# A slot-attention decoder on one core: gate biases laid in PSUM by ScalarE, slots blended on GpSimd, inverse roots in four groups

## The chip, the core and the metric

The kernel runs on one core of a Trainium2 chip. The metric is the device time of one execution in microseconds; lower is better. Three runs of the kernel before took 504.4, 504.52 and 506.17 us, median 504.52 us. The engines are PE (TensorE; PEld is its weight load), DVE (VectorE), ACT (ScalarE), POOL (GpSimd) and SP (SyncE, which here only issues DMAs).

## The reference

One decoder layer on x (8 sequences of 256 tokens, 128 channels): masked self-attention over 16 heads with a normalisation; then three rounds of slot attention against a second input, which is where the change lies; then a mixture of eight experts. Cut to the middle part:

```python
Pn = rmsnorm(P, input_norm_w); k_proj = Pn @ Wk.T; v_proj = Pn @ Wv.T
for _ in range(3):                                   # NUM_ITERS
    sn = rmsnorm(slots, slot_norm_w)                 # slots * rsqrt(mean(slots^2) + eps) * w
    q_proj = sn @ Wq.T
    scores = einsum('bkd,bmd->bkm', q_proj, k_proj) * D ** -0.5
    attn = softmax(scores, axis=-2)                  # over the slots k
    attn = attn / (sum(attn, axis=-1) + eps)
    updates = einsum('bkm,bmd->bkd', attn, v_proj)
    gx = updates @ wih.T + bih                       # 384 columns: r, z, n
    gh = slots @ whh.T + bhh
    r = sigmoid(xr + hr); z = sigmoid(xz + hz); n = tanh(xn + r * hn)
    slots = (1 - z) * n + z * slots                  # = (slots - n) * z + n
```

## The kernel before

**Tiling.** The slots `h` are 2048 rows of 128 channels, held as 16 tiles of 128 rows by 128 columns in float32. One *block* is one of the eight sequences: 256 rows, two tiles. Three rounds times eight sequences make 24 blocks (`BLOCKS`), n = 0 to 23. A block of a later round needs only its own sequence's slots from eight blocks before.

**The software pipeline.** There is no scheduler. Every engine has a function `step(n, k)` written by hand, and runs the steps in order; within one step it works on several blocks, each at another stage. The middle 16 steps are a loop of two turns with eight steps each, those before and behind it are written out. An engine starts an instruction only when the one ahead of it has started and its semaphores are reached, so a wait holds back all that stands behind it on that engine. In step k:

- PE: `turn_updates(k)` (L739), `score_slots(k+2)` (L720), `update_slots(k+1)` (L731), `turn_slots(k+3)` (L711, L713), `gates(k)`. The gates of block n fill two PSUM banks (4 and 5 for an even n, 6 and 7 for an odd one), one for each tile, each with three matmuls that add up: `ones_b` by `bias` (L748, 128x512 in bfloat16, which lays the biases), updates by `w_ih` (L749), slots by `w_hh` (L750).
- ACT: `keep_updates(k)` (L1516, waits for PE's turned updates, and PE's gates of the same block wait for it), `half_tanh(k-1)` (L1521, waits for the gates), `new_tanh(k-1)` (L1526, waits for DVE), `exponents(k+2)` (L1510, twice), `keep_turned(k+3)` (L1502), and for n < 16 `squares(k-1)` (L1532, twice, waits `h_ready`, that is for the blend).
- DVE: `candidate(k-1)` (L1122, L1123, wait for `half_tanh`), `maxima(k+2)` (L1099), `blend(k-1)` (L1131 to L1133, wait for `new_tanh`, and end in `h_ready`), `scale_updates(k+1)` (L1113 to L1115), `scale_values(k+2)` (L1105, L1106), a piece of `slot_scale` (the inverse root of the mean square by two or three Newton steps, small instructions L900 to L906), `normalise_slots(k+4)` (L1092). In the last round `second_stats` adds the statistics of the next normalisation.
- POOL: idle in the first two rounds; in the last it adds the residual to finished slots (`second_sum`, L435) and normalises half of the tiles (L441).

**The groups of `slot_scale`.** The 16 inverse roots of a round come in three groups, tiles 0 to 5, 6 to 11 and 12 to 15; each group's 12 small instructions stand in two halves, in the steps in which block n-1 has j = 2 and 3, 5 and 6, 7 and 0.

**Ahead of the pipeline** PE runs 20 warming matmuls (L498) while DVE forms the first inverse roots.

Of the kernel before, what the change touches and what calls it, by code (L numbers as in the profile page):

```python
# [11 lines left out]
ALU = mybir.AluOpType  # L12
# [3 lines left out]
P = 128  # L16
B8 = 8
# [8 lines left out]
ITERS = 3  # L26
# [12 lines left out]
def build(nc, x, ctx_in, ln_scale, ln_bias, qkv_w, out_w, Wq, Wk, Wv, wih, whh, bih, bhh,  # L39
          slot_w, input_w, w_g, c_fc, c_proj, out):  # L40
    with ExitStack() as ctx:
# [147 lines left out]
        def carve(pool, n):  # L189
# [10 lines left out]
        sn = carve(pool_k, 512).rearrange("p (r t d) -> p r t d", r=2, t=2)  # L200
        tmp = carve(pool_k, 256).rearrange("p (t d) -> p t d", t=2)
        tmp2 = carve(pool_k, 256).rearrange("p (t d) -> p t d", t=2)
        sq_out = carve(pool_k, 8 * D)

        hot_lo = sb("hot_lo", [P, QN, P], BF16)
# [10 lines left out]
        ld_w = [sem(f"ld_w{i}") for i in range(3)]  # L216
        pool_link = sem("pool_link")
        biases = sem("biases")
        ones_ready = sem("ones_ready")
# [18 lines left out]
            "x1_ready", "x1T_full", "x1T_free", "h0_full", "h0_free", "x1n_ready"))  # L238

        (sn_ready, t12_full, snh_ready, sB_full, negmax, exB, vr_ready, u_full, upd_ready, t3_full, updT_ready,  # L240
         g_full, sq_ready, rz_ready, npre_ready, new_ready, h_ready) = (sem(n) for n in (
# [58 lines left out]
        LAST_BANKS = (6, 7, 0, 1, 2)  # L300
        BLOCKS = ITERS * B8

        @block.sync
# [59 lines left out]
        def _(pool):  # L363
# [62 lines left out]
            for j in range(4):  # L426
                pool.wait_ge(h0_free, j + 1)
                pool.tensor_copy(quarter(x1n, j), quarter(h, j)).then_inc(x1n_ready, 1)


            def second_sum(b):
# [62 lines left out]
        def _(pe):  # L494
# [240 lines left out]
            def turn_updates(n, b):  # L735
# [4 lines left out]
                last.then_inc(t3_full, 1)  # L740

            def gates(n, b):

                pe.wait_ge(updT_ready, n + 1)
                wait(pe, npre_ready, n - 1)
                for t in range(2):
                    bank = ps[:, 4 + 2 * (b % 2) + t, :]
                    pe.matmul(bank, ones_b[:, :], bias[:, :], start=True, stop=False)  # L748
                    pe.matmul(bank[:, 0:3 * D], updT[:, b % 2, t * P:(t + 1) * P], w_ih[:, :], start=False, stop=False)  # L749
                    last = pe.matmul(bank[:, D:4 * D], snh[:, b % 4, 256 + t * P:256 + (t + 1) * P], w_hh[:, :],  # L750
                                     start=False, stop=True)
                last.then_inc(g_full, 1)
# [14 lines left out]
            pe.wait_ge(biases, 1)  # L767
            pe.wait_ge(h0_free, 4)
            for k in range(-3, 3):
                step(k, k)  # L770
# [117 lines left out]
        def _(dve):  # L888
# [246 lines left out]
            def step(n, k, base):  # L1135
                if 0 <= k - 1:
                    candidate(n - 1, (k - 1) % 8, base)
                if 0 <= k + 2 < BLOCKS:
                    maxima(n + 2, (k + 2) % 8)
                if k == 1:  # L1140

                    dve.wait_ge(x1n_ready, 4)
                if 0 <= k - 1:
                    blend(n - 1, (k - 1) % 8, base)
                if 0 <= k + 1 < BLOCKS:
                    scale_updates(n + 1, (k + 1) % 8, base)
                if 0 <= k + 2 < BLOCKS:
                    scale_values(n + 2, (k + 2) % 8, base)

                j = (k - 1) % 8  # L1150
                if 0 <= k - 1 < BLOCKS - 8 and j in (2, 3, 5, 6, 7):
                    group = (0, 6) if j < 5 else (6, 12) if j < 7 else (12, 16)
                    if j in (2, 5, 7):

                        dve.wait_ge(sq_ready, n)
                    slot_scale(*group, base, j in (2, 5, 7), j in (3, 6))
                if j == 0 and 8 <= k - 1 <= BLOCKS - 8:
                    slot_scale(12, 16, base, False, True)
                if 0 <= k + 4 < BLOCKS:
                    normalise_slots(n + 4, (k + 4) % 8)  # L1160
                if isinstance(n, int) and n >= BLOCKS - 5:
                    second_stats(n)
# [42 lines left out]
            done = links[0]  # L1205
            PER_IT = 8 * (2 + 2 + 1 + 1) + 3 * 12
            with dve.Fori(0, ITERS - 1) as it:
# [158 lines left out]
        def _(act):  # L1366
# [151 lines left out]
            def half_tanh(n, b):  # L1518
# [3 lines left out]
                               ).then_inc(rz_ready, 1)  # L1522

            def new_tanh(n, b):
                act.wait_ge(npre_ready, n + 1)
                act.activation(new[:, b % 2, :, :], new[:, b % 2, :, :], ACT.Tanh).then_inc(new_ready, 1)  # L1526
# [9 lines left out]
            def step(n, k):  # L1536
                if 0 <= k < BLOCKS:
                    keep_updates(n, k % 8)
                if 0 <= k - 1:
                    half_tanh(n - 1, (k - 1) % 8)  # L1540
                if 0 <= k - 1:
                    new_tanh(n - 1, (k - 1) % 8)
                if 0 <= k + 2 < BLOCKS:
                    exponents(n + 2, (k + 2) % 8)
                if 0 <= k + 3 < BLOCKS:
                    keep_turned(n + 3, (k + 3) % 8)
                if 0 <= k - 1 < BLOCKS - 8:
                    squares(n - 1, (k - 1) % 8)

            for k in range(-3, 3):  # L1550
                step(k, k)
# [68 lines left out]
```

## Time and profile before

| | |
|---|---|
| median of three runs | 504.52 us |
| the profiled execution | 504.44 us, its span 502.5 us |
| PE busy | 416.4 us (83% of the span) |
| DVE busy | 327.5 us (65%) |
| ACT busy | 223.9 us (45%) |
| POOL busy | 140.2 us (28%) |

The slot-attention pipeline takes about 200 to 345 us of the span. The page's second part cuts the span into 40 slices of 12.6 us; a digit is the busy share in tenths, and PEclk is the TensorE clock that was granted, in tenths of full speed (9 stands for 90% or more):

```profile
PE   4769999999999997799999999975775999889200
DVE  5545776676798947568898898988883342223154
ACT  3778766666645332455665666431200323322001
POOL 4559100000030001000000000141047777777641
PEclk9999999999999997999999999997657999988755
```

Slices 16 to 27, counted from 0, are the slot attention. Engine rows are shares of time in which something ran; a busy PE is not PE at its peak.

### The profile page before, as it was taken

How to read it: one execution, taken by the hardware profiler on the slowest of the kernel's cores; microseconds unless marked ns; L12 is line 12 of the kernel's file. 1: busy time of each engine (PE TensorE's matmuls, PEld its weight loads, DVE VectorE, ACT ScalarE, POOL GpSimd, SP SyncE). 2: the span in 40 equal slices, each digit the busy share in tenths (PEclk: the TensorE clock that was granted, in tenths of full speed). 3: DMA queues.
4: the chain of work that ended last, by engine and by line, in shares of the span. 5: the costliest groups of instructions: out<-in, count | busy, mean ns of one | idle time of the engine just before them, and what ended most of it. 6: DMA issues, size and time to landing. Idle time of an engine off the chain costs nothing.

```text
span 502.5 us, 12916 instructions
## 1 busy us (share of the span) xinstructions
PE 416.4 (83%) x5141; PEld 324.9 (65%) x5153; DVE 327.5 (65%) x1040; ACT 223.9 (45%) x523; POOL 140.2 (28%) x173
## 2 busy tenths in 40 slices
PE   4769999999999997799999999975775999889200
PEld 1447787887887783577777777744334999788200
DVE  5545776676798947568898898988883342223154
ACT  3778766666645332455665666431200323322001
POOL 4559100000030001000000000141047777777641
PEclk9999999999999997999999999997657999988755
DMA  6750000000000300000000000001102344431162
GB/s 186 197 168 3 3 4 4 3 3 4 3 5 5 79 10 1 1 1 0 3 1 0 0 0 1 0 2 42 42 12 47 92 99 120 106 94 54 52 167 84
DMA packets 27265, 21.29 MB, mean 42 GB/s; under 512 B 3014, under 2 KB 23628, under 8 KB 27212
## 3 DMA queue, kind: packets, MB, share of 16 engines
q1 hardware_dynamic: 21964, 14.24, 10.0%
q0 software_dynamic: 2560, 5.25, 4.1%
q10 hardware_dynamic: 2688, 1.05, 0.9%
q8 instruction: 39, 0.64, 0.5%
q14 instruction: 14, 0.11, 0.1%
HBM read 13.71 MB, written 6.82 MB: 41 GB/s over the span
## 4 chain that ended last, share of the span: by engine, by line
PE 45%; DVE 20%; POOL 16%; issue 7%; ACT 7%; DMA 3%; SPq 1%; ACTq 0%; DVEq 0%; POOLq 0%
POOL pool_x L456 8%; POOL results L467 8%; PE ps L749 5%; PE ps L750 5%; PE ps L589 4%; PE ps L720 4%; PE ps L517 4%; PE ps L731 3%; PE ps L576 3%; PE ps L519 3%; PE ps L518 3%; PE ps L560 3%; DMA xg<-results 2%; PE ps L787 1%; DVE hot_lo L1273 1%
## 5 line engine op out<-in xcount | busy, mean ns | idle before, releaser
L1575 ACT ACTIVATE hT<-ps 128x640 f32<-128x640 f32 x32 | 22.6, 705 | 76.5 <-PE ps L519 76.2
L456 POOL DMA_INDIRECT pool_x<-x_rows,t_src x40 | 40.2, 1006 | 17.8 <-issue 11.9
L467 POOL DMA_INDIRECT results<-pool_a,t_dst x40 | 39.1, 978 | 12.2 <-issue 12.2
L435 POOL TENSOR_TENSOR wqkv<-wqkv,pool_x 128x256 f32<-128x256 f32 x7 | 5.0, 723 | 132.6 <-DVE wqkv L1133 132.6
L859 PE MATMUL ps<-cpr,hT 128*128 128x128 f32 x280 | 36.0, 293 | 4.8 <-DVE pool_a L1321 4.8
L749 PE MATMUL ps<-w_ih,pool_k 128*128 128x384 f32 x96 | 38.8, 486 | 1.3 <-ACT pool_k L1516 0.7
L750 PE MATMUL ps<-w_hh,pool_a 128*128 128x384 f32 x96 | 38.8, 486 | 0.0
L859 PEld LDWEIGHTS ps<-cpr,hT 128*128 128x128 f32 x280 | 35.0, 208 | 5.6 <-DVE pool_a L1321 5.6
L589 PE MATMUL ps<-wo,ctxT 128*128 128x128 f32 x256 | 32.6, 280 | 0.7 <-DVE ctxT L971 0.7
L498 PE MATMUL ps<-ones_b 128*128 128x512 bf16 x86 | 27.6, 487 | 5.8 <-DMA xg<-in_x 5.8
L517 PE MATMUL ps<-lnT_hi,w_hi 128*128 128x512 f32 x64 | 28.4, 444 | 3.9 <-DVE lnT_lo L933 1.7
L589 PEld LDWEIGHTS ps<-wo,ctxT 128*128 128x128 f32 x256 | 29.8, 191 | 2.2 <-issue 1.1
L576 PEld LDWEIGHTS ps<-pt,pool_v 32*64 32x64 f32 x2048 | 23.7, 130 | 10.7 <-issue 10.4
L1404 ACT ACTIVATE pc<-sc 128x512 f32<-128x512 f32 x16 | 10.1, 631 | 42.4 <-DVE sc L952 42.4
L424 POOL TENSOR_TENSOR ctx_t<-ctx_t,c_r 128x512 f32<-128x512 f32 x4 | 4.5, 1150 | 86.5 <-DVE c_rt L993 86.5
L576 PE MATMUL ps<-pt,pool_v 32*64 32x32 f32 x2048 | 26.9, 224 | 1.2 <-issue 1.2
L720 PE MATMUL ps<-pool_a,pool_x 128*128 128x256 f32 x96 | 25.0, 383 | 2.7 <-ACT pool_a L1502 2.6
L1321 DVE TENSOR_TENSOR pool_a<-ps,t_wt 128x640 f32<-128x640 f32 x7 | 5.8, 825 | 31.8 <-DMA results<-pool_a,t_dst 22.6
L1510 ACT ACTIVATE pool_k<-ps,n_mx 128x256 f32<-128x256 f32 x48 | 22.3, 470 | 9.3 <-DVE n_mx L1099 9.3
L750 PEld LDWEIGHTS ps<-w_hh,pool_a 128*128 128x128 f32 x96 | 18.2, 190 | 12.7
L731 PEld LDWEIGHTS ps<-pool_k 128*128 128x128 f32 x192 | 25.1, 191 | 1.5 <-DVE pool_k L1106 0.3
L731 PE MATMUL ps<-pool_k 128*128 128x129 f32 x192 | 25.4, 275 | 0.1
(267 smaller groups left out, 1065.2 us busy)
## 6 DMA issues: line engine op xcount, KB each, us to landing
results<-zeros SPq DMA_DIRECT2D x4, 512.0 KB, 4.6
cfc<-in_L_ffn_c_fc SPq DMA_DIRECT2D x8, 256.0 KB, 2.8
cpr<-in_L_ffn_c_proj SPq DMA_DIRECT2D x8, 256.0 KB, 3.8
wqkv<-in_L_attn_qkv_kernel SPq DMA_DIRECT2D x6, 256.0 KB, 4.1
xg<-in_x SPq DMA_DIRECT2D x16, 64.0 KB, 2.7
x_rows<-pool_v SPq DMA_DIRECT2D x2, 512.0 KB, 3.2
xg<-results SPq DMA_DIRECT2D x4, 256.0 KB, 5.8
ctx_t<-results ACTq DMA_DIRECT2D x4, 256.0 KB, 6.3
```

The costliest lines, as they stand in the source:

```text
L456: pool.indirect_dma_start(xe[:, c, :], None, x2_rows[:, :], bass.IndirectOffsetOnAxis(t_src[:, c:c + 1], 0)).then_inc(ld_xe[e], 16)
L467: pool.indirect_dma_start(results[:, :], bass.IndirectOffsetOnAxis(t_dst[:, c:c + 1], 0), eo[:, r, j, :], None).then_inc(returned[r], 16)
L498: pe.matmul(ps[:, bank, :], ones_b[:, :], ones_b[:, :].unsqueeze(1).to_broadcast([P, 4, P]), start=True, stop=True)
L517: pe.matmul(bank, lhs_hi, rhs_hi, start=True, stop=False)
L576: last = pe.matmul(ps[DH * z:DH * z + DH, 2 + q, 256 + QB * hp:256 + QB * hp + QB], v[rows, m % GL, hd * DH:(hd + 1) * DH], pt[rows, m % 2 ...
L589: last = pe.matmul(ps[:, 7, 0:P], ctxT[:, hp, :], wo[:, hp, :], start=(hp == 0), stop=(hp == HP - 1))
L720: last = pe.matmul(ps[:, 1, m * 256:(m + 1) * 256], kq[:, (2 * b + m) * P:(2 * b + m + 1) * P], snh[:, b % 4, 0:256], start=True, stop=True)
L731: last = pe.matmul(ps[:, 2, t * 256:t * 256 + D + 1], e_m[:, b % 2, m, t * P:(t + 1) * P], vr[:, b % 2, m, :], start=(m == 0), stop=(m == 1))
L749: pe.matmul(bank[:, 0:3 * D], updT[:, b % 2, t * P:(t + 1) * P], w_ih[:, :], start=False, stop=False)
L750: last = pe.matmul(bank[:, D:4 * D], snh[:, b % 4, 256 + t * P:256 + (t + 1) * P], w_hh[:, :], start=False, stop=True)
L859: last = pe.matmul(ps[:, 6 + bank, col:col + P], hT[:, r, f, j * P:(j + 1) * P], cpr[:, r, f, :], start=(f == 0), stop=(f == FC - 1))
L1575: act.activation(hT[:, r, f, :].rearrange("p (b n) -> p b n", b=2), ps[:, b0:b0 + 2, 0:CAP // 2], ACT.Gelu).then_inc(gelu_done, 1)
```

## The change

Three edits, all in the slot-attention pipeline.

1. *Biases by ACT.* The two bias matmuls of each block go. PE lays the biases once into banks 4 to 7 (`seed_banks`, four matmuls ahead of the pipeline), ACT keeps a copy in SBUF (`bias_all`), and from block 2 on ACT copies it, 128x1024, into the block's two banks (`seed_gates(k+1)`, between `keep_turned` and `squares`); the matmuls of the gates add to what lies there. PE's gates wait for `seeded` where they waited for `npre_ready`.
2. *Blend on POOL.* For blocks 0 to 17 POOL blends, with four instructions of 128x256: h - n, then z = 0.5 t + 0.5, then the product, then the sum, which raises `h_ready`. Blocks 18 to 23 (`LATE` = 18) stay with DVE's three.
3. *Inverse roots in four groups* of four tiles, each in two halves: the first in the steps in which block n-1 has an even j, the second in the following step. They wait for one block less of `squares` than before.

```diff
@@ -199,8 +199,11 @@
+        tmp3 = carve(pool_k, 256).rearrange("p (t d) -> p t d", t=2)
+        z_part = carve(pool_k, 256).rearrange("p (t d) -> p t d", t=2)
+        bias_all = carve(pool_k, 4 * D)
...
+        LATE = BLOCKS - B8 + 2
...
+
+            def blend(n, b):
+
+                pool.wait_ge(new_ready, n + 1)
+                hb = h[:, 2 * b:2 * b + 2, :]
+                nb = new[:, b % 2, :, :]
+                pool.tensor_tensor(tmp3, hb, nb, ALU.subtract).then_inc(blend_link, 1)
+                pool.tensor_scalar(z_part, trz[:, b % 2, :, D:2 * D], 0.5, 0.5, ALU.mult, ALU.add).then_inc(blend_link, 1)
+                pool.wait_ge(blend_link, 3 * n + 2)
+                pool.tensor_tensor(tmp3, tmp3, z_part, ALU.mult).then_inc(blend_link, 1)
+                pool.wait_ge(blend_link, 3 * n + 3)
+                pool.tensor_tensor(hb, tmp3, nb, ALU.add).then_inc(h_ready, 1)
+                pool.wait_ge(h_ready, n + 1)
+
+            for n in range(2):
+                blend(n, n % 8)
+            with pool.Fori(0, ITERS - 1) as it:
+                for n in range(2, 10):
+                    blend(8 * it + n, n % 8)
 
             def second_sum(b):
 
...
+            def seed_banks():
+
+                for bank in range(4, 8):
+                    last = pe.matmul(ps[:, bank, :], ones_b[:, :], bias[:, :], start=True, stop=True)
+                last.then_inc(bias_full, 1)
+
             def gates(n, b):
 
                 pe.wait_ge(updT_ready, n + 1)
-                wait(pe, npre_ready, n - 1)
+                if isinstance(n, int) and n < 2:
+                    pe.wait_ge(bias_kept, 1)
+                else:
+                    pe.wait_ge(seeded, n - 1)
                 for t in range(2):
                     bank = ps[:, 4 + 2 * (b % 2) + t, :]
-                    pe.matmul(bank, ones_b[:, :], bias[:, :], start=True, stop=False)
-                    pe.matmul(bank[:, 0:3 * D], updT[:, b % 2, t * P:(t + 1) * P], w_ih[:, :], start=False, stop=False)
+                    pe.matmul(bank[:, 0:3 * D], updT[:, b % 2, t * P:(t + 1) * P], w_ih[:, :], start=False, stop=False,
+                              skip_group_check=True)
                     last = pe.matmul(bank[:, D:4 * D], snh[:, b % 4, 256 + t * P:256 + (t + 1) * P], w_hh[:, :],
-                                     start=False, stop=True)
+                                     start=False, stop=True, skip_group_check=True)
                 last.then_inc(g_full, 1)
 
             def step(n, k):
...
             pe.wait_ge(h0_free, 4)
+            seed_banks()
...
                     maxima(n + 2, (k + 2) % 8)
-                if k == 1:
-
-                    dve.wait_ge(x1n_ready, 4)
-                if 0 <= k - 1:
+                if k - 1 >= LATE:
+                    if k - 1 == LATE:
+                        dve.wait_ge(h_ready, LATE)
                     blend(n - 1, (k - 1) % 8, base)
                 if 0 <= k + 1 < BLOCKS:
                     scale_updates(n + 1, (k + 1) % 8, base)
...
-                if 0 <= k - 1 < BLOCKS - 8 and j in (2, 3, 5, 6, 7):
-                    group = (0, 6) if j < 5 else (6, 12) if j < 7 else (12, 16)
-                    if j in (2, 5, 7):
-
-                        dve.wait_ge(sq_ready, n)
-                    slot_scale(*group, base, j in (2, 5, 7), j in (3, 6))
-                if j == 0 and 8 <= k - 1 <= BLOCKS - 8:
-                    slot_scale(12, 16, base, False, True)
+                if 2 <= k - 1 <= LATE - 1:
+                    t0 = 4 * ((j // 2 - 1) % 4)
+                    if j % 2 == 0:
+
+                        dve.wait_ge(sq_ready, n - 1)
+                    slot_scale(t0, t0 + 4, base, j % 2 == 0, j % 2 == 1)
                 if 0 <= k + 4 < BLOCKS:
                     normalise_slots(n + 4, (k + 4) % 8)
                 if isinstance(n, int) and n >= BLOCKS - 5:
...
-            PER_IT = 8 * (2 + 2 + 1 + 1) + 3 * 12
+            PER_IT = 8 * (2 + 1 + 1) + 4 * 12
...
+            def seed_gates(n, b):
+
+                act.wait_ge(npre_ready, n - 1)
+                act.activation(ps[:, 4 + 2 * (b % 2):6 + 2 * (b % 2), :],
+                               bias_all[:, :].unsqueeze(1).to_broadcast([P, 2, 4 * D]), ACT.Copy).then_inc(seeded, 1)
+
...
                     exponents(n + 2, (k + 2) % 8)
                 if 0 <= k + 3 < BLOCKS:
                     keep_turned(n + 3, (k + 3) % 8)
+                if 2 <= k + 1 < BLOCKS:
+                    seed_gates(n + 1, (k + 1) % 8)
                 if 0 <= k - 1 < BLOCKS - 8:
                     squares(n - 1, (k - 1) % 8)
 
+            act.wait_ge(bias_full, 1)
+            act.activation(bias_all, ps[:, 4, :], ACT.Copy).then_inc(bias_kept, 1)
```

**ACT, one step in the loop.** Its row of instructions before; `ps` is PSUM, `pool_k` holds the small tiles of the pipeline, `sq` the sums of squares:

```order
L1516 ACTIVATE pool_k<-ps 128x256 [waits t3_full]
L1521 ACTIVATE pool_k<-ps 128x512 [waits h_ready,g_full]
L1526 ACTIVATE pool_k<-pool_k 128x256 [waits npre_ready]
L1510 ACTIVATE pool_k,den<-ps,n_mx 128x256 [waits vr_ready,u_full,negmax]
L1510 ACTIVATE pool_k,den<-ps,n_mx 128x256
L1501 REGISTER_ALU
L1502 ACTIVATE pool_a<-ps 128x512 [waits t12_full]
L1532 ACTIVATE pool_k,sq<-wqkv 128x128 [waits h_ready]
L1532 ACTIVATE pool_k,sq<-wqkv 128x128
```

and the same step now (L1548 is what L1516 was, L1553 is L1521, L1564 is L1526, L1542 is L1510, L1534 is L1502, L1570 is L1532):

```order
L1548 ACTIVATE pool_k<-ps 128x256 [waits t3_full]
L1553 ACTIVATE pool_k<-ps 128x512 [waits h_ready,g_full]
L1564 ACTIVATE pool_k<-pool_k 128x256 [waits npre_ready]
L1542 ACTIVATE pool_k,den<-ps,n_mx 128x256 [waits vr_ready,u_full,negmax]
L1542 ACTIVATE pool_k,den<-ps,n_mx 128x256
L1533 REGISTER_ALU
L1534 ACTIVATE pool_a<-ps 128x512 [waits t12_full]
L1559 ACTIVATE ps<-pool_k 128x1024 [waits npre_ready]
L1570 ACTIVATE pool_k,sq<-wqkv 128x128 [waits h_ready]
L1570 ACTIVATE pool_k,sq<-wqkv 128x128
```

One instruction, L1559, has come in ahead of the squares. The squares' wait has the same name and value, but it is now POOL that raises `h_ready`.

**POOL, one block in the loop,** where before there was nothing between the copies of the first slots and the last round's sums:

```order
L442 TENSOR_TENSOR pool_k<-wqkv,pool_k 128x256 [waits new_ready]
L443 TENSOR_SCALAR pool_k<-pool_k 128x256
L444 ISA
L445 TENSOR_TENSOR pool_k<-pool_k 128x256 [waits blend_link]
L446 REGISTER_ALU
L447 TENSOR_TENSOR wqkv<-pool_k 128x256 [waits blend_link]
L439 REGISTER_ALU [waits h_ready]
```

`new_ready` is raised by ACT's `new_tanh`; `wqkv` holds the slots `h`. The block's four instructions follow on each other.

**DVE, from the candidate's second instruction to the values,** before:

```order
L1123 SCALAR_TENSOR_TENSOR pool_k<-pool_k,ps 128x256 [waits dve_link]
L1097 REGISTER_ALU
L1099 TENSOR_REDUCE n_mx<-ps 128x2 [waits exB,sB_full]
L1131 TENSOR_TENSOR pool_k<-wqkv,pool_k 128x256 [waits new_ready]
L895 REGISTER_ALU
L1132 SCALAR_TENSOR_TENSOR pool_k<-pool_k 128x256 [waits dve_link]
L895 REGISTER_ALU
L1133 SCALAR_TENSOR_TENSOR wqkv<-pool_k 128x256 [waits dve_link]
L1113 TENSOR_SCALAR r_sum<-ps 128x2 [waits t3_full,u_full]
```

and now, up to the first of the small instructions of `slot_scale` (L1141 is what L1106 was, and L939 what L904 was):

```order
L1158 SCALAR_TENSOR_TENSOR pool_k<-pool_k,ps 128x256 [waits dve_link]
L1132 REGISTER_ALU
L1134 TENSOR_REDUCE n_mx<-ps 128x2 [waits exB,sB_full]
L1148 TENSOR_SCALAR r_sum<-ps 128x2 [waits t3_full,u_full]
L930 REGISTER_ALU
L1149 RECIPROCAL r_sum<-r_sum 128x2 [waits dve_link]
L930 REGISTER_ALU
L1150 TENSOR_TENSOR pool_k<-ps,r_sum 128x256 [waits dve_link]
L1140 RECIPROCAL pool_k<-den 128x2 [waits u_full,exB]
L930 REGISTER_ALU
L1141 TENSOR_TENSOR pool_k<-pool_x,pool_k 128x2x128 [waits dve_link]
L939 TENSOR_TENSOR rt<-r_h 128x4
```

The three instructions of the blend and their wait for `new_ready` are gone from DVE, and the updates follow at once on the maxima.

## Rows read from the trace of the kernel before

**Rows 1.** Stretches: length, then busy us of each engine, granted clock, DMA share.

```profile
core 0: us, PE busy (x) PEld busy (x) DVE busy (x) ACT busy (x) POOL busy (x), PEclk, DMA share, GB/s
199.00:201.00 2.00, 2.00 (x11) 0.86 (x10) 1.77 (x8) 0.00 (x0) 0.00 (x0) 1.00 0.00 0
214.81:301.60 86.79, 86.37 (x441) 64.94 (x448) 75.26 (x254) 54.01 (x193) 0.00 (x0) 1.00 0.00 1
301.60:317.87 16.27, 16.22 (x84) 12.18 (x84) 14.26 (x46) 9.55 (x32) 2.13 (x3) 1.00 0.00 1
317.87:345.41 27.54, 20.09 (x92) 13.03 (x92) 23.39 (x93) 8.69 (x24) 9.12 (x12) 0.99 0.07 19
```

**Rows 2.** Waits, 214.81 to 301.60: total us, times, longest.

```profile
ACT pool_k L1516 <- PE ps L739: 16.6, 17, 2.3
ACT pool_k L1526 <- DVE pool_k L1123: 15.5, 16, 1.1
ACT pool_k L1510 <- DVE n_mx L1099: 3.0, 16, 0.2
```

**Rows 3.** Timeline of ACT, starts of L1516: start us, us, engine, line, tiles.

```profile
214.81 0.38 ACT L1516 ACTIVATE pool_k<-ps 128x256 f32<-128x256 f32 x1 [2.32 <-PE ps L739]
...
301.60 0.39 ACT L1516 ACTIVATE pool_k<-ps 128x256 f32<-128x256 f32 x1 [0.89 <-PE ps L739]
...
317.87 0.39 ACT L1516 ACTIVATE pool_k<-ps 128x256 f32<-128x256 f32 x1 [1.50 <-PE ps L739]
```

**Rows 4.** Timeline of one steady step, 270 to 282 us, all engines.

```profile
271.05 0.38 PE L748 MATMUL ps<-bias,ones_b 128*128 128x512 bf16 x1
...
271.26 0.81 PE L749 MATMUL ps<-w_ih,pool_k 128*128 128x384 f32 x2
...
274.48 0.38 ACT L1516 ACTIVATE pool_k<-ps 128x256 f32<-128x256 f32 x1 [0.92 <-PE ps L739]
...
274.76 0.59 ACT L1521 ACTIVATE pool_k<-ps 128x512 f32<-128x512 f32 x1
...
275.42 0.41 DVE L1122 SCALAR_TENSOR_TENSOR pool_k<-pool_k,ps 128x256 f32<-128x256 f32 x1
...
276.32 0.42 ACT L1526 ACTIVATE pool_k<-pool_k 128x256 f32<-128x256 f32 x1 [0.97 <-DVE pool_k L1123]
...
276.81 0.42 DVE L1131 TENSOR_TENSOR pool_k<-wqkv,pool_k 128x256 f32<-128x256 f32 x1
...
276.92 0.47 ACT L1510 ACTIVATE pool_k<-ps,n_mx 128x256 f32<-128x256 f32 x1 [0.19 <-DVE n_mx L1099]
...
277.84 0.59 ACT L1502 ACTIVATE pool_a<-ps 128x512 f32<-128x512 f32 x1
...
278.32 0.32 ACT L1532 ACTIVATE pool_k<-wqkv 128x128 f32<-128x128 f32 x1
...
278.81 0.20 ACT L1532 ACTIVATION_READ_ACCUMULATOR pool_k<-wqkv 128x1 f32 x1
...
278.98 0.43 DVE L1106 TENSOR_TENSOR pool_k<-pool_x,pool_k 128x256 f32<-128x256 f32 x1
```

**Rows 5.** Groups of instructions on POOL, by form: busy us, mean ns.

```profile
L441 POOL TENSOR_SCALAR pool_v<-wqkv,mv,rs 128x128 f32<-128x128 f32 x8 | 6.3, 791 | 2.4 <-DVE rt L1192 2.4
L435 POOL TENSOR_TENSOR wqkv<-wqkv,pool_x 128x256 f32<-128x256 f32 x7 | 5.0, 723 | 132.6 <-DVE wqkv L1133 132.6
L428 POOL COPY pool_x<-wqkv 128x512 f32<-128x512 f32 x4 | 2.4, 611 | 51.3 <-ACT wqkv L1496 51.3
L412 POOL TENSOR_SCALAR b_part<-b_cut,ident 3x512 f32<-3x512 bf16 x1 | 1.6, 1572 | 0.1
L407 POOL COPY b_sum<-b_rows 3x128 f32<-3x128 f32 x1 | 0.3, 281 | 0.1
```

**Rows 6.** Timeline where POOL and DVE work at once, 314.5 to 347 us.

```profile
316.16 1.41 POOL L435 TENSOR_TENSOR wqkv<-wqkv,pool_x 128x256 f32<-128x256 f32 x2 [4.66 <-DVE wqkv L1133]
...
316.92 0.93 DVE L1106 TENSOR_TENSOR pool_k<-pool_x,pool_k 128x256 f32<-128x256 f32 x1
```

**Rows 7.** Instructions of line 424: duration ns min/median/max, first and last start.

```profile
L424 POOL TENSOR_TENSOR ctx_t<-ctx_t,c_r x4: 1035/1040/1488, 138.4 to 141.8; 128x512 f32<-128x512 f32 x4
```

More of the change, by code:

```diff
@@ L217, in build @@
         pool_link = sem("pool_link")
+        blend_link = sem("blend_link")
         biases = sem("biases")
@@ L238, in build @@
             "x1_ready", "x1T_full", "x1T_free", "h0_full", "h0_free", "x1n_ready"))
+        bias_full, bias_kept, seeded = sem("bias_full"), sem("bias_kept"), sem("seeded")
         (sn_ready, t12_full, snh_ready, sB_full, negmax, exB, vr_ready, u_full, upd_ready, t3_full, updT_ready,
```

## The prediction

> **What bounds the kernel now.** I read the stretches first, then the waits, then one step in the timeline. In the stretch from 214.81 to 301.60 us PE is busy for 86.37 of 86.79 us at the full clock, DVE for 75.26, ACT for 54.01, POOL for none [rows 1]. Its ends are the starts of L1516 in steps 1 and 17, so it holds 16 steps, and a step takes 86.79 / 16 = 5.42 us [rows 1, 3]. The waits say the same: in these steps ACT waits for PE's turned updates (L739), 16.6 us in 17 times [rows 2]. So PE bounds steps 1 to 19; from 301.60 to 317.87 there are three more at 5.42 us [rows 3], PE still full (16.22 of 16.27 us). From 317.87 on PE is busy for 20.09 of 27.54 us and DVE for 23.39 [rows 1]: the last steps are DVE's.
>
> Under PE lies a chain that the change makes longer, and I take its times from one steady step, counted from the start of L1516 at 274.48 us [rows 4]. L1521 starts at 0.28, DVE's L1122 at 0.94, `new_tanh` (L1526) runs from 1.84 to 2.26, the exponents start at 2.44, `keep_turned` (L1502) at 3.36, the squares (L1532) at 3.84. They end at 4.53; a next instruction of ACT could start at 4.42, since ACT starts one about 0.1 us before the end of the one ahead (L1502 ends at 278.43, L1532 starts at 278.32). The next L1516 starts at 5.42. ACT therefore has 1.00 us to spare in a step, and only that.
>
> **The change, part by part.** The profiled execution took 504.44 us, 0.08 below the median of 504.52; I add to 504.44.
>
> *Bias matmuls removed.* L748 starts at 271.05 and L749 behind it at 271.26: 0.21 us each, two a block [rows 4]. PE's step falls from 5.42 to 5.00 us. In step 0, 0.42 us are won outright.
>
> *Banks laid once.* Four such matmuls, 0.84 us, stand ahead of the first block. PE is busy for all of 199 to 201 us with its warming row [rows 1], when the first slots become ready, so I charge the whole: +0.84. ACT's copy of one bank (a 128x512, 0.59 as L1502 [rows 4]) lies beside PE's first transposes.
>
> *Seeds on ACT.* The trace has no 128x1024 on ACT. From 256 columns (0.38) to 512 (0.59) a column costs 0.21 / 256 us [rows 4]; 1024 take 0.59 + 2 x 0.21 = 1.01, and 0.90 from start to start. The bounds are 0.59 (if the broadcast source cost nothing more than L1502) and 1.18 (twice it). With 0.90 the squares can start at 3.84 + 0.90 = 4.74, and the next L1516 at 4.74 + 0.58 = 5.32. So ACT alone makes a step of 5.32 where PE could do 5.00: three quarters of what PE gives back is taken here, while blocks have squares.
>
> *Blend off DVE.* Three instructions of 0.42 us each, as L1131 [rows 4], with the gaps between them about 1.4 us a step less, on a DVE that is not what the step waits for (75.26 of 86.79 us busy [rows 1], and no wait of length on it in these steps beside `new_tanh`'s [rows 2], which is the candidate's and stays): nothing by itself. The updates are formed earlier, which PE, full as it was, does not need.
>
> *Blend on POOL.* Here the step is decided. ACT's squares of the same block wait for `h_ready`, and behind them in ACT's queue stand `keep_updates` of the next block, which PE's gates wait for, and `half_tanh`, for which the next candidate, the next `new_tanh` and so POOL's next blend wait. That closes a ring: new_tanh, blend, squares, L1516, L1521, candidate, new_tanh. Nothing of it runs ahead, so a step cannot be shorter than the ring. The three two-input instructions are of the form of L435, 128x256, 0.72 us each [rows 5]. The fourth is a tensor-scalar with two operations on 256 columns, which the trace does not have. L441, two operations on 128 columns, takes 0.79, and L412, one operation on 512 columns, 1.57 [rows 5]; on the line between them 256 columns are 0.79 + 0.78 / 3 = 1.05 us. Lower bound: a plain copy, 0.28 at 128 and 0.61 at 512 columns [rows 5], 0.39 at 256. Upper bound: twice L441, 1.58. I take 1.05, the operation's own rows. Handovers are 0.07 each (L1521 ends at 275.35, DVE starts at 275.42 [rows 4]); there are four. Blend: 3 x 0.72 + 1.05 + 4 x 0.07 = 3.49 us. The squares start at 2.26 + 3.49 = 5.75, well behind the seed's end at 4.74, and the step is 5.75 + 0.58 = 6.33.
>
> *POOL and DVE at once.* L1106 takes 0.43 alone [rows 4] and 0.93 when it starts at 316.92, beside the second of POOL's two instructions, which ends at 317.57 [rows 6]: it stood until about then. The other way round, POOL's L424 takes 1.04 three times and 1.49 once [rows 7]. In the new step the values (L1106) are due at about 3.6 (the exponents are through when L1502 starts, at 3.36, and a small reciprocal stands between), in the middle of the tensor-scalar, which runs from 3.12 to 4.17. They wait for its end and run before the product, which costs the ring 0.43 less the handover, 0.37 us. Bounds: 0, and 0.7 if one of the small instructions of the inverse roots gets in before the sum as well. Step: 6.33 + 0.37 = 6.70 us. DVE has then some 3.7 us of work in it (75.26 / 16 = 4.70, less 1.4, plus 0.3 for the fourth group), so its own delays are hidden.
> The Trainium skill ("SBUF — State Buffer", section "Who interferes with whom") says that a DVE instruction with two SBUF inputs and a GpSimd instruction that reads SBUF exclude each other, the second fully blocked. By that rule this term cannot be nil in any step in which they meet. The trace agrees, with 0.93 for 0.43 and 1.49 for 1.04 [rows 6, 7].
>
> *Inverse roots.* Twelve more small DVE instructions in eight steps, hidden; their wait allows the squares to be a block later, and the slots of block n+4 are due on PE only a step later.
>
> *Behind the ring.* Block 16 has no squares, so steps 17 to 19 run at PE's 5.00: -3 x 0.42 = -1.26. From 317.87 on DVE sets the pace with the same instructions: nothing.
>
> **Sum:** 504.44 + 0.84 - 0.42 + 16 x (6.70 - 5.42) - 1.26 = 504.44 - 0.84 + 20.48 = 524.1 us.
>
> **The rivals.**
> *Cheap tensor-scalar.* The same ring, with the fourth instruction at the copy's price: step 6.33 - 0.66 = 5.67 without contention, 6.04 with it. 504.44 - 0.84 + 16 x 0.25 = 507.6, or with 0.62, 513.5 us. For it: it has one input and constants, where L441 and L412 read scalars from memory. Against it: L441 costs more for half the columns than L435 with two inputs.
> The Trainium skill ("GPSIMD Engine Reference", section 4.1) sends elementwise work to VectorE, GpSimd being about twice as slow with two inputs and roughly at line rate with one. The first half agrees with 0.72 here against DVE's 0.42 [rows 4, 5]; the second would give this rival's 513.5.
>
> *Dearer ring.* Tensor-scalar at 1.58 and contention at 0.37 to 0.7: step 7.23 to 7.56, 532.6 to 537.8 us. For it: L441 doubled is the only f32 row with two operations.
>
> *The blend is hidden, faster.* If `h_ready` came before the seed ends, at 4.74, the step would be ACT's 5.32: 504.44 - 0.84 - 1.6 = 502.0. If the seed were short too, as L1502, PE's 5.00 would hold: 504.44 - 0.84 - 16 x 0.42 = 496.9. The point is a blend of 4.74 - 2.26 = 2.48 us, and three L435 with the handovers are 2.44 already, which leaves 0.04 for the fourth instruction. DVE's blend would pass; POOL's hardly.
>
> *The clock.* With PE busy for 5.0 of 6.7 us it might be granted less. From 317.87 on it was busy for 73% and kept 0.99 [rows 1]. At the half level its 10 us would be the step: 504.44 - 0.84 + 16 x 4.6 = 577 us.
>
> **How the numbers follow.** Forecast (step 6.4 to 7.1, 519 to 530 us) 0.55; cheap tensor-scalar 0.23; dearer ring 0.13; clock 0.02; hidden 0.04; and 0.03 for something between hidden and cheap that ends near no change. What this kernel can tell from no change is 0.5%, 2.5 us, so 502.0 to 507.0 is the same. Faster 0.04, same 0.03, slower 0.93. The range leaves out the cheap case without contention and most of the dearer one: 511 to 533.
>
> **What would show it.** Right: ACT waits some 1 us for POOL before each L1532 of blocks 0 to 15 and no longer for L739; starts of L1516 6.7 us apart in 16 steps; a tensor-scalar of about 1.05 on POOL; PE busy for about 75% there at clock 1.00; L1106 or POOL's product longer than 0.43 or 0.72; steps 17 to 19 at 5.00. Wrong: starts 5.3 apart with no wait for POOL (the seed bounds), or 5.67 to 6.0 (the tensor-scalar was a copy's price), or DVE waited for ahead of `new_tanh` because its blocked instructions ran into the next step, which would lengthen the ring from the other side.

## The result and the profile after

The changed kernel takes 510.71 us (median of four runs, 509.97 to 512.6) beside 504.46 us for the kernel before on the same chip: a ratio of 1.0117, with a 95% interval of 1.0072 to 1.0161. It is slower by about 6 us. The forecast was slower, 524.1 us with a range of 511 to 533: the sign came true, the forecast growth was three times the measured one, and the median lies 0.3 us below the range. The step that came, 5.70 us, is close to that of the first rival, the cheap tensor-scalar without contention (5.67); the time of 507.6 worked out from it is 3 us too low, chiefly because that sum has the ring hold 16 steps, where it holds 18, and counts on a gain behind it. The profiled execution took 510.51 us, its span 508.4.

The page of the changed kernel, first part and slices (compare the table and the slices shown ahead of the prediction):

```profile
span 508.4 us, 12959 instructions
...
PE 410.7 (81%) x5109; PEld 318.7 (63%) x5109; DVE 330.0 (65%) x1010; ACT 244.2 (48%) x546; POOL 187.5 (37%) x245
...
PE   4969999999999978898998999875854999988100
...
ACT  2778666666554432467777777642110232322001
POOL 4459000000120000044544454242047777777741
PEclk9999999999999997999999999997678999989655
```

POOL, which stood still in slices 16 to 24 (counted from 0), is now about half busy from slice 17 on, and PE is no longer full. The granted clock keeps its full level there, 1.00 in the stretches below.

Beyond the line numbers given with the change: L1559 is the seed, L1157 and L1158 are the candidate, L1119 and L935 to L941 the small instructions of `slot_scale`, L1127 is `normalise_slots`, L736 PE's transpose of what it forms, L764 PE's turned updates; L442, L443, L445, L447 are POOL's subtraction, z, product and sum. The stretches that answer to [rows 1], cut at starts of L1548; columns as there:

```profile
215.29:317.91 102.62, 94.86 (x478) 69.72 (x477) 86.50 (x254) 77.21 (x234) 47.48 (x73) 1.00 0.00 1
317.91:323.24 5.33, 4.14 (x19) 2.54 (x19) 4.99 (x16) 3.69 (x11) 1.50 (x3) 1.00 0.00 0
```

The first stretch holds steps 1 to 18. A step takes 102.62 / 18 = 5.70 us, where it took 5.42; PE is busy for 92% of it. The waits in it, total us, times, longest, to set beside [rows 2]:

```profile
ACT pool_k L1564 <- DVE pool_k L1158: 16.1, 17, 1.0
...
PE ps L736 <- DVE pool_k L1127: 6.9, 14, 0.6
...
ACT pool_k L1570 <- POOL wqkv L447: 4.5, 16, 0.3
...
ACT pool_k L1548 <- PE ps L764: 1.9, 1, 1.9
```

ACT's wait for PE is gone but for the first time, and the squares wait for POOL's sum in every step, 0.28 us each. That is the new link. One step in the timeline, to set beside [rows 4]:

```profile
300.84 0.36 ACT L1548 ACTIVATE pool_k<-ps 128x256 f32<-128x256 f32 x1
...
302.17 0.42 DVE L1158 SCALAR_TENSOR_TENSOR pool_k<-pool_k,ps 128x256 f32<-128x256 f32 x1
...
302.62 0.42 ACT L1564 ACTIVATE pool_k<-pool_k 128x256 f32<-128x256 f32 x1 [0.94 <-DVE pool_k L1158]
...
303.12 0.73 POOL L442 TENSOR_TENSOR pool_k<-wqkv,pool_k 128x256 f32<-128x256 f32 x1 [2.91 <-ACT pool_k L1564]
...
303.81 0.40 POOL L443 TENSOR_SCALAR pool_k<-pool_k 128x256 f32<-128x256 f32 x1
...
304.30 0.73 POOL L445 TENSOR_TENSOR pool_k<-pool_k 128x256 f32<-128x256 f32 x1
304.48 0.83 DVE L1141 TENSOR_TENSOR pool_k<-pool_x,pool_k 128x256 f32<-128x256 f32 x1
...
304.62 1.03 ACT L1559 ACTIVATE ps<-pool_k 128x1024 f32<-128x1024 f32 x1
...
305.11 0.79 POOL L447 TENSOR_TENSOR wqkv<-pool_k 128x256 f32<-128x256 f32 x1
305.23 0.68 DVE L939 TENSOR_TENSOR rt<-r_h 128x4 f32<-128x4 f32 x1
...
305.93 0.31 ACT L1570 ACTIVATE pool_k<-wqkv 128x128 f32<-128x128 f32 x1 [0.28 <-POOL wqkv L447]
...
306.53 0.36 ACT L1548 ACTIVATE pool_k<-ps 128x256 f32<-128x256 f32 x1
```

Read it as the ring of the prediction: keep_updates at 300.84, `new_tanh` ends at 303.04, POOL's four instructions run from 303.12 to 305.90, the squares start at 305.93 and the next keep_updates at 306.53. From the end of `new_tanh` to the squares are 2.89 us. The seed (1.03 us) ends at 305.65, ahead of POOL's sum. And twice DVE is held up by POOL: L1141 takes 0.83 instead of 0.43 and ends 0.28 us behind POOL's product (305.31 and 305.03), L939 takes 0.68 instead of 0.16 and ends with POOL's sum. No semaphore joins these instructions. The recorded expectations call this the *port*, and so does the text below.

**Where the 5.9 us of span came from.** Step 1 starts at 215.29 instead of 214.81: +0.48, the four seeding matmuls less the bias matmuls of block 0. The 18 steps: 102.62 for 97.64 (214.81 to 312.45), +4.98. From there to the start of the last `new_tanh`: 32.99 for 32.54, +0.45. Together 5.91; behind it nothing differs.

### The profile page after: what moved, and what is told of

It reads as the page before. It is cut to its first block, busy times and chain, and to the rows that moved or that the text cites. A ratio compares the mean times of both kernels' runs of the same rounds, so it can differ in the third digit from the quotient of the medians.

```text
span 508.4 us, 12959 instructions
## 1 busy us (share of the span) xinstructions
PE 410.7 (81%) x5109; PEld 318.7 (63%) x5109; DVE 330.0 (65%) x1010; ACT 244.2 (48%) x546; POOL 187.5 (37%) x245
## 3 DMA queue, kind: packets, MB, share of 16 engines
q10 hardware_dynamic: 2688, 1.05, 0.9%
## 4 chain that ended last, share of the span: by engine, by line
PE 25%; POOL 25%; DVE 21%; issue 16%; ACT 8%; DMA 2%; SPq 1%; POOLq 0%; ACTq 0%; DVEq 0%
POOL pool_x L481 8%; POOL results L492 8%; PE ps L614 4%; PE ps L542 4%; PE ps L601 3%; PE ps L544 3%; PE ps L543 3%; POOL wqkv L447 3%; PE ps L585 2%; POOL pool_k L445 2%; POOL pool_k L442 2%; DMA xg<-results 1%; PE ps L822 1%; DVE hot_lo L1305 1%; POOL pool_k L443 1%
## 5 line engine op out<-in xcount | busy, mean ns | idle before, releaser
L442 POOL TENSOR_TENSOR pool_k<-wqkv,pool_k 128x256 f32<-128x256 f32 x18 | 13.1, 727 | 70.7 <-ACT pool_k L1564 70.7
L894 PE MATMUL ps<-cpr,hT 128*128 128x128 f32 x280 | 34.4, 285 | 4.9 <-DVE pool_a L1353 4.9
L894 PEld LDWEIGHTS ps<-cpr,hT 128*128 128x128 f32 x280 | 33.4, 200 | 5.7 <-DVE pool_a L1353 5.6
L601 PEld LDWEIGHTS ps<-pt,pool_v 32*64 32x64 f32 x2048 | 23.7, 130 | 10.4 <-issue 10.2
L1542 ACT ACTIVATE pool_k<-ps,n_mx 128x256 f32<-128x256 f32 x48 | 22.3, 469 | 9.4 <-DVE n_mx L1134 9.4
L1564 ACT ACTIVATE pool_k<-pool_k 128x256 f32<-128x256 f32 x24 | 10.0, 416 | 32.4 <-DVE pool_k L1158 32.4
```

Source lines behind the costliest of these rows:

```text
L442: pool.tensor_tensor(tmp3, hb, nb, ALU.subtract).then_inc(blend_link, 1)
L601: last = pe.matmul(ps[DH * z:DH * z + DH, 2 + q, 256 + QB * hp:256 + QB * hp + QB], v[rows, m % GL, hd * DH:(hd + 1) * DH], pt[rows, m % 2 ...
L894: last = pe.matmul(ps[:, 6 + bank, col:col + P], hT[:, r, f, j * P:(j + 1) * P], cpr[:, r, f, :], start=(f == 0), stop=(f == FC - 1))
```

## The experiments

Each was timed beside the kernel before, whose median was 505.68 us for e1 to e4, 506.07 for e5 to e8 and 505.06 for e9 to e11; the intervals are those of the ratio. e8, e9 and e10 have one time each. A *step* is the distance between starts of `keep_updates`. None of them leaves out work of the kernel; e8, e9 and e10 form z by another instruction.

**e1: the seeds alone**, on the kernel before.

```diff
+            seed_banks()
-                    pe.matmul(bank, ones_b[:, :], bias[:, :], start=True, stop=False)
+                if 2 <= k + 1 < BLOCKS:
+                    seed_gates(n + 1, (k + 1) % 8)
```

> The kernel before with the first edit alone: ACT seeds the gate banks, DVE blends, three groups. Ring theory (the step is as long as the ring through POOL's blend and the squares' wait, and without POOL in it ACT's own work sets it): starts of keep_updates 5.3 us apart in 18 steps where before 5.42, no wait for POOL, about 503 us. Seed theory (the 1.03 us instruction on ACT is what made the step 5.70): 5.7 apart and about 510 us. Port theory (DVE and POOL block each other, and DVE's late instructions made the step): 5.3, about 503 us, since POOL does nothing here.

Measured: 508.56 us, ratio 1.0079 (1.0048 to 1.0109). Slower, which only the seed theory had said, and not by its mechanism: no step takes 5.7. Of steps 1 to 18 six take 6.12 or 6.13 us and the others 5.33 to 5.51. Its waits name the cause, over 216 to 307 us (L1544 is `new_tanh`, L1135 the candidate, L1096 the first small instruction, L1550 the squares):

```profile
ACT pool_k L1544 <- DVE pool_k L1135: 19.6, 16, 1.7
...
DVE var L1096 <- ACT pool_k L1550: 3.5, 6, 0.6
```

Six times DVE's first instruction of `slot_scale` waits 0.6 us for ACT's squares, which the seed has pushed back; DVE is late, and ACT then waits up to 1.7 us for the candidate. The 5.33 of the other steps is what the prediction had worked out for ACT with a seed (5.32).

**e7: seeds and four groups**, DVE blends. To e1 is added:

```diff
-                        dve.wait_ge(sq_ready, n)
-                    slot_scale(*group, base, j in (2, 5, 7), j in (3, 6))
+                        dve.wait_ge(sq_ready, n - 1)
+                    slot_scale(t0, t0 + 4, base, j % 2 == 0, j % 2 == 1)
```

> The seeds of ACT and the four groups, DVE blends, squares at the end of ACT's step. With the seeds alone the steps in which slot_scale waits for squares of the block just blended took 6.1 us, the others 5.33 to 5.44. Squares-wait theory (the seed puts the squares later, and three groups wait for the newest block; four groups wait for one block less): no 6.1 any more, all steps 5.4, about 505 us. If something else made those steps long: some stay at 6.1 and the time at 508.

Measured: 506.04 us, ratio 1.0006 (0.9976 to 1.0036); no step of 6.1 is left, most take 5.41 to 5.44 and three 5.61 to 5.69. So the third edit is what makes the first bearable. Its two parts, the groups of four and the wait for one block less of squares, were not tried apart; the wait is the likely one, as e1's rows name it. The gain of 0.1 us a step is gone all the same: with six small instructions in every step DVE is busy for 50.65 of the 55 us from 245 to 300 and waits for no other engine.

**e11: four groups alone**, on the kernel before.

> The kernel before with the third edit alone: four groups, waiting for one block less of squares; DVE blends, PE lays the biases. DVE-capacity theory (with six small instructions in every step DVE needs 5.43, the same as PE): 5.43 a step, no change, 505 to 506 us beside a kernel before of about 506. If the small instructions were free: the same. If DVE now bounds above PE: 5.5 a step and 1 to 2 us more.

Measured: 505.94 us, ratio 1.0008 (0.9978 to 1.0037), 5.42 or 5.43 in nearly every step. No effect by itself. PE bounds there (busy for all of 245 to 300 us).

**e2: blend on POOL without seeds.** The changed kernel with L748's matmuls back and `seed_gates` gone.

> The changed kernel with PE's bias matmuls back and no seeds: POOL blends, four groups. Ring theory: the seed ends ahead of the blend and is not in the ring, so 5.70 a step as in the changed kernel, about 510 us (0.5 less at the start). Seed theory: 5.42 a step, 504.5 us. Port theory: 5.7, about 510 us.

Measured: 512.05 us, ratio 1.0107 (1.0064 to 1.015), steps of 5.69. The seeds are out of the ring: with them or without, a step is as long. The seed theory falls, since ACT has 1.03 us less to do in each step here. The squares (here L1553) simply wait longer for POOL's sum (L446), 1.2 us in each step:

```profile
ACT pool_k L1553 <- POOL wqkv L446: 21.5, 18, 1.3
```

**e3: z ahead of the wait.** POOL forms z as soon as the first tanh is through, and waits for `new_tanh` behind it. The wait is carried by a tiny instruction, and the rest of the blend stays.

```diff
+                pool.wait_ge(rz_ready, n + 1)
+                pool.tensor_tensor(gate_c[:, :], zeros[:, 0:1], zeros[:, 1:2], ALU.add)
+                pool.tensor_scalar(z_part, trz[:, b % 2, :, D:2 * D], 0.5, 0.5, ALU.mult, ALU.add).then_inc(blend_link, 1)
                 pool.wait_ge(new_ready, n + 1)
                 pool.tensor_tensor(tmp3, hb, nb, ALU.subtract).then_inc(blend_link, 1)
-                pool.tensor_scalar(z_part, ...)
```

> The changed kernel with POOL's tensor-scalar (0.40 us, 0.49 from start to start) ahead of the wait for new_tanh, held by a tiny POOL instruction that waits for the first tanh. Same work, ring shorter by 0.49. Ring theory: 5.21 from the ring, but ACT's own work with the seed is 5.32, so 5.3 a step, squares wait for POOL little or not: 510.7 - 18 x 0.38 = about 504 us. Seed theory: unchanged 5.7, 510.7 us. Port theory: POOL is as busy as before and meets DVE at other places; 5.5 to 5.7, 507 to 511 us.

Measured: 503.95 us, ratio 0.998 (0.9956 to 1.0004), steps of 5.33. POOL does the same work and 0.19 us more, the ring is shorter by 0.49, and the step falls by 0.37, to ACT's own floor, and no wait of the squares for POOL is left. As the ring theory said; the changed kernel's loss is gone, and the interval holds 1. Two starts of `keep_updates` (here L1551):

```profile
262.31 0.38 ACT L1551 ACTIVATE pool_k<-ps 128x256 f32<-128x256 f32 x1
...
267.65 0.38 ACT L1551 ACTIVATE pool_k<-ps 128x256 f32<-128x256 f32 x1
```

**e4: the squares out of the ring.** ACT squares the block before, in the 0.95 us in which it waits for the candidate.

```diff
+                if 0 <= k - 2 < BLOCKS - 8:
+                    squares(n - 2, (k - 2) % 8)
                 if 0 <= k - 1:
                     new_tanh(n - 1, (k - 1) % 8)
...
-                if 0 <= k - 1 < BLOCKS - 8:
-                    squares(n - 1, (k - 1) % 8)
```

> The changed kernel with ACT's squares one block later, between half_tanh and new_tanh, where ACT stands idle for some 0.95 us; the slots they need were blended in the step ahead, so nothing waits for POOL. Same instructions on every engine. Ring theory: the ring is cut and ACT has 4.7 us a step, so PE bounds again, now at 5.0 a step: 510.7 - 18 x 0.7 = about 498 us, faster than the kernel before. Seed theory: ACT has the same amount of work, 5.7 a step and 510.7 us. Port theory: DVE is blocked as often as now and bounds at 5.4 to 5.7: 505 to 511 us.

Measured: 507.58 us, ratio 1.0046 (1.0019 to 1.0073). Here both remaining theories are half right, and the steps tell them apart. From step 1: 4.99, 5.00, 4.99, 5.33, 5.56, and 5.55 to 5.59 (once 5.75) up to step 18. In the first three the ring is cut and PE bounds at 5.00, as forecast; ACT waits for PE again:

```profile
220.34 0.39 ACT L1548 ACTIVATE pool_k<-ps 128x256 f32<-128x256 f32 x1 [0.15 <-PE ps L764]
...
225.34 0.38 ACT L1548 ACTIVATE pool_k<-ps 128x256 f32<-128x256 f32 x1 [0.15 <-PE ps L764]
```

From step 4 on DVE has its small instructions of `slot_scale`, and a second ring shows that lay 0.13 us under the first:

```profile
274.37 0.79 POOL L447 TENSOR_TENSOR wqkv<-pool_k 128x256 f32<-128x256 f32 x1
274.49 0.69 DVE L1119 TENSOR_SCALAR var<-sq 128x4 f32<-128x4 f32 x1
...
275.22 0.17 DVE L935 TENSOR_SCALAR rt<-var 128x4 int32<-128x4 int32 x1
...
276.22 0.43 DVE L1127 TENSOR_TENSOR pool_k<-wqkv,r_h 128x256 f32<-128x256 f32 x1
276.56 0.42 DVE L1157 SCALAR_TENSOR_TENSOR pool_k<-pool_k,ps 128x256 f32<-128x256 f32 x1
...
277.47 0.42 ACT L1564 ACTIVATE pool_k<-pool_k 128x256 f32<-128x256 f32 x1 [1.19 <-DVE pool_k L1158]
```

The first small instruction (L1119) stands from 274.49 until POOL's sum ends at 275.16; the five others, the normalised slots and the candidate follow without a gap, then `new_tanh`, and POOL's next blend waits for that. No semaphore leads from POOL's sum to DVE here: the link is the port. The other part of the loss lies behind the ring: step 19 takes 6.28 us for 5.42 and step 20 6.04 for 5.50, where DVE has its own blend again and stands once more, 0.72 us, beside POOL's next instruction (L460, the residual sum).

**e5: both**, e4 with the z of e3.

> The changed kernel with both edits: squares one block later in ACT's gap, and POOL's tensor-scalar ahead of the wait for new_tanh. With the squares out of the ring the step was 5.0 in the first four steps and 5.57 from the step on in which DVE's small instructions begin. Port-ring theory (the first DVE instruction that meets POOL stands until POOL's sum has ended, and the rest of DVE's row, then the candidate and new_tanh, follow it): POOL's sum ends 0.49 earlier after new_tanh, so 5.57 - 0.49 = 5.1 a step, about 499 us, under the kernel before. DVE-amount theory (DVE simply has too much to do with six small instructions in each step): unchanged 5.57, 507.5 us.

Measured: 502.42 us, ratio 0.9927 (0.9894 to 0.996): faster than the kernel before. Steps 1 to 4 take 4.99 to 5.00, the later ones 5.17 to 5.22 (once 5.38), where the port-ring theory said 5.1 and the DVE-amount theory 5.57. DVE's work is the same as in e4, so its amount is not what bound e4; ending POOL's sum 0.49 earlier took 0.37 off the step. The time is 3.65 us under the kernel before where 5.5 was forecast (499 beside 504.46), for the step is 0.1 longer than that, and step 19 takes 5.92 for 5.42. A remainder of the second ring stays (L450 is POOL's sum, L942 a small instruction, L1160 the candidate):

```profile
276.79 0.79 POOL L450 TENSOR_TENSOR wqkv<-pool_k 128x256 f32<-128x256 f32 x1
276.92 0.68 DVE L942 TENSOR_TENSOR rt<-r_h 128x4 f32<-128x4 f32 x1
...
278.97 0.41 DVE L1160 SCALAR_TENSOR_TENSOR pool_k<-pool_k,ps 128x256 f32<-128x256 f32 x1
```

**e6: no blend on POOL.** Seeds, four groups, squares in the gap; DVE blends.

> No blend on POOL: DVE blends all blocks; seeds on ACT, four groups, squares one block later in ACT's gap. DVE-capacity theory (before, DVE had no idle time in the steps with six small instructions, 5.43 us from candidate to candidate, and four groups give every step six): 5.4 a step, 504 to 505 us, no gain though PE needs 5.0 only. If DVE had room: 5.0, about 498 us.

Measured: 506.11 us, ratio 1.0009 (0.9975 to 1.0044), steps of 5.0 until the small instructions begin and 5.42 to 5.67 from then on. Without POOL DVE has no room for PE's 5.0: it waits for no other engine and is busy for 50.66 of 55 us from 245 to 300. So something has to leave DVE for the seeds to pay; the blend on POOL is a way, if it is out of both rings.

**e8, e9, e10: what the tensor-scalar costs.** The step of the prediction that failed is its price. Three runs, each changing only that instruction (e8 and e10 also fill a tiny tile with the constants once).

```diff
# e8
-  pool.tensor_scalar(z_part, trz[...], 0.5, 0.5, ALU.mult, ALU.add)
+  pool.tensor_scalar(z_part, trz[...], half_c[:, 0:1], half_c[:, 0:1], ALU.mult, ALU.add)
# e9
+  pool.tensor_scalar(z_part, trz[...], -1.0, 0.5, ALU.subtract, ALU.mult)
# e10
+  pool.tensor_scalar(z_part, trz[...], half_c[:, 0:1], half_c[:, 1:2], ALU.subtract, ALU.mult)
```

> The changed kernel, its tensor-scalar on POOL taking its two constants from a 128x1 tile in memory instead of from the instruction. Pointer theory (this is what made L441 cost 0.79 for 128 columns): the instruction takes 1.0 to 1.6 instead of 0.40, the step grows by as much, 5.7 to 6.3 or 6.9, and the time to 521 to 532 us, what was predicted for the change. Otherwise (the cost of L441 came from elsewhere): 0.40, 5.7, 511 us.

> The changed kernel with z formed as (t - (-1)) * 0.5, the pair of operations of L441, constants in the instruction. Operation-pair theory (subtract then multiply costs more on POOL than multiply then add): well over 0.40 us, 0.8 to 1.5, the step longer by as much, 6.1 to 6.8. Form-blind theory (the pair does not matter): 0.40 and 5.7 a step, 511 us.

> The same with both constants read from memory, so all of L441 but its width: 256 columns for 128. With multiply and add from memory it took 0.55. If the price of L441 (0.79 for 128 columns) comes from its operations and its pointers, this takes 1.0 to 1.6 and the step 6.3 to 6.9; if it comes from something else of L441, 0.55 and 5.86.

The group of this instruction among POOL's groups, in the changed kernel (columns: busy us, mean ns of one, idle before it):

```profile
L443 POOL TENSOR_SCALAR pool_k<-pool_k 128x256 f32<-128x256 f32 x18 | 7.3, 404 | 0.0
```

The same group in e8:

```profile
L445 POOL TENSOR_SCALAR pool_k<-pool_k,half_c 128x256 f32<-128x256 f32 x18 | 10.0, 554 | 0.0
```

In e9:

```profile
L443 POOL TENSOR_SCALAR pool_k<-pool_k 128x256 f32<-128x256 f32 x18 | 19.3, 1070 | 0.0
```

And in e10:

```profile
L445 POOL TENSOR_SCALAR pool_k<-pool_k,half_c 128x256 f32<-128x256 f32 x18 | 21.9, 1219 | 0.0
```

Reading the constants from memory costs 0.15 us with either pair. The pair decides: multiply then add takes 0.40, subtract then multiply 1.07, for the same elements and the same result. The step followed: 5.86, 6.30 and 6.46 us in nearly all steps; the times were 514.37, 522.64 and 523.95 us. The pointer theory of e8 got the sign, with 0.15 us where it said 0.6 to 1.2; the operation-pair theory of e9 holds. The e10 instruction is L441 at twice its width, 1.22 for 0.79, so L441's price is that of its pair and its pointers. L412, a single multiplication on three partitions with bfloat16 input, 1.57 us at 512 columns, is explained by none of these runs.

## Why the prediction was right and wrong, step by step

- *PE bounds before, at 5.42; bias matmuls worth 0.42 a step; ACT's floor with the seed 5.32.* Right: 5.00 in e4 and e5, 5.33 in e1 and e3. The seed took 1.03 us for 1.01. The range given for it, 0.59 to 1.18, was not needed.
- *The ring through POOL's blend.* Right, and its cause shown by e2 (the seed can go, the step stays), e3 (shorter ring, shorter step) and e4 (ring cut, 5.00).
- *Blend on POOL, 3.49 us.* Here the step failed, in the term "tensor-scalar with two operations on 256 columns", taken as 1.05 from L441 and L412 and measured at 0.40. The rows were of the same instruction name, but L441 subtracts and multiplies. With that pair, in e9, it takes 1.07, the step 6.30 where 6.33 was worked out without contention, and the kernel 522.6 us. L412, the other end of the line, differed in operation, partitions and input type as well. The three two-input instructions took 0.73, 0.73 and 0.79 for 0.72, the handovers 0.03 to 0.09, and z starts 0.04 us before the subtraction ends.
- *POOL and DVE at once, 0.37 on the ring.* The second failed step. On the ring it cost 0.06 (the sum takes 0.79, and 0.73 in e9). They do meet in every step, but POOL's product has started when DVE's L1141 comes (304.30 against 304.48), and so it is DVE that stands: 0.40 us at L1141 and 0.52 at the next. The Trainium skill ("SBUF — State Buffer", section "Who interferes with whom") has the order of issue decide which of the two blocks; the trace agrees for the product and L1141. The term does not come true at the forecast's own price of z either. In e9 z takes 1.07, L1141 starts inside it in all 18 steps, as forecast, takes its 0.42 to 0.43 us and ends before the product starts. There the measurement differs from the page's rule, cited in the prediction, that such a pair excludes each other; the measurement decides.
- *"DVE's own delays are hidden".* Only just. In e4 a ring through the port came out at 5.57, 0.13 under the step of the changed kernel. The forecast had named such a ring among what would show it wrong, without pricing it.
- *Inverse roots hidden.* Right for the time (e11: 1.0008), wrong in weight: together with the seeds the groups are worth 0.7%, some 3.7 us (ratio 1.0079 in e1, 1.0006 in e7).
- *Sixteen steps.* Wrong. Inside ACT's loop the test `k - 1 < BLOCKS - 8` looks at the loop's own k, at most 10, so the squares run in all looped steps, for 18 blocks and not 16; the trace has the squares 36 times, two a block, in the kernel before (L1532) as in the changed one (L1570). The ring held 18 steps, and steps 17 and 18 gave back nothing. Step 19 took 5.33 for 5.42, and step 20 6.04 for 5.50, where DVE is busy for 5.80 us: +0.45 where I had -1.26.
- *The start.* +0.42 forecast, +0.48 measured.

The forecast missed the profiled 510.51 by 13.6 us. It had 16 x 1.00 us too much for the step, of which 10.4 are the tensor-scalar and 5.0 the contention; 2.3 us the other way, from the two steps, the tail and the start, made up for a part of that by chance. With the measured step alone its sum would give 504.44 - 0.84 + 16 x 0.28 = 508.1; only with the measured count, tail and start does it close: 504.44 + 0.48 + 18 x 0.28 + 0.45 = 510.4.

The Trainium skill ("GPSIMD Engine Reference", section 4.1) puts GpSimd at roughly line rate with one input and has it about twice as slow as VectorE with two. With two inputs POOL took 0.73 us here for DVE's 0.42. With one, multiply-add agrees, 0.40 us for 256 columns beside the copy's 0.39 (estimated from [rows 5]), and subtract-multiply, 1.07, does not; the measurement decides.

## What to carry to other kernels

When a step is moved to a slower engine, look for who waits for its result and what stands behind that waiter in its queue: here ACT's squares closed a ring of 5.70 us, and over 18 steps that cost 5 us against the 5.42 of before. The repair was not a faster blend but a later reader and an earlier start: use the result one block later, in a gap the reader has anyway, and do the part that needs only early inputs ahead of the wait. Neither alone was shown faster than the kernel before (1.0046 and 0.998); both together were (0.9927). And an instruction's price is that of its operations, not of its name: the pair, the operands' place and the width must all match before a row of the trace is used as its price.

## What the runs showed of the hardware that was not expected

POOL's tensor-scalar on 128x256 in float32: multiply then add 0.40 us, subtract then multiply 1.07; a constant pair from memory adds 0.15.

POOL's two-input product holds up DVE's two-input L1141 (0.83 us for 0.43); its long tensor-scalar did not. In e9 L1141 runs its 0.43 us right through it, in all 18 steps, and so does the same instruction in e10:

```profile
282.88 1.07 POOL L443 TENSOR_SCALAR pool_k<-pool_k 128x256 f32<-128x256 f32 x1
...
283.54 0.43 DVE L1141 TENSOR_TENSOR pool_k<-pool_x,pool_k 128x256 f32<-128x256 f32 x1
...
283.89 0.16 DVE L1119 TENSOR_SCALAR var<-sq 128x4 f32<-128x4 f32 x1
284.03 0.73 POOL L445 TENSOR_TENSOR pool_k<-pool_k 128x256 f32<-128x256 f32 x1
284.08 0.70 DVE L935 TENSOR_SCALAR rt<-var 128x4 int32<-128x4 int32 x1
```

while L935, four columns wide and with one input, stands for 0.5 us beside the product. Why the long tensor-scalar leaves DVE alone is open; only this pairing was seen. The short one is not free of DVE the other way round: in e5, from step 5 on, it starts just after DVE's `normalise_slots` (L1130) has started and takes 0.58 to 0.61 us, as here, and 0.40 to 0.41 in the steps before:

```profile
273.44 0.42 DVE L1130 TENSOR_TENSOR pool_k<-wqkv,r_h 128x256 f32<-128x256 f32 x1
...
273.53 0.59 POOL L444 TENSOR_SCALAR pool_k<-pool_k 128x256 f32<-128x256 f32 x1
```
